# The start of a gated cross-attention and mixture-of-experts kernel: first loads split and put in another order, and products of a constant operand on TensorE in pair 0

## The chip, the cores and the metric

The kernel runs on one core of a Trainium2 chip. The metric is the device time of one execution in microseconds; three runs of the kernel before have a median of 242.53 us (242.36 to 243.3). The trace is of one more execution, taken by the profiler.

## The reference

x is 16 x 128 x 256 in float32, the context has the same shape. The program computes, with D = 256, 16 heads and 16 experts:

```
x = x + tanh(g_xattn) * xattn(layernorm(x), ctx)
x = x + tanh(g_ffn)   * moe(layernorm(x))

xattn(q_in, kv):
    q    = feature_map(q_in @ Wq.T)            # where(x > 0, x + 1, exp(x))
    gate = sigmoid(q_in @ Wg.T + bg)
    k, v = split(kv @ Wkv.T);  k = feature_map(k)
    per head: summary = k.T @ v;  z = 1 / (q . sum(k) + eps)
    return ((q @ summary) * z * gate) @ Wo.T

moe(x):   shared expert silu(x @ sw1) @ sw2, and a router (sigmoid scores,
          2 of 4 groups, 2 of 16 experts, normalised weights) with
          experts silu(x @ w1[e]) @ w2[e]
```

## The kernel before

The 2,048 rows are worked on in 16 blocks of 128, two blocks a pair, so that there are 8 pairs. The attention runs pair by pair in a software pipeline over the engines. Every engine has its own program, and semaphores order them; there is no planner, the order of each engine's program is written out by hand.

For a pair, TensorE transposes the normalised rows (`transpose_first`, L1193), projects the context to keys and values (`project`, L1202), projects queries and gate (`project_q_gate`, L1254), sums keys times values (`summarize`, L1276), and multiplies queries with the masked summary (`attend`, L1287). ACT copies and applies exponentials (`front`, L655; `back`, L687), DVE forms the features, the mask and the quotient (`step_of_pair`, L976), POOL computes the scale of the normalisation (`norm_scale`, L504) and splits weights and context into high and low parts (`split_weight`, L532) that pairs 2 to 7 multiply instead of whole float32. Pairs 0 and 1 use whole float32. Routing runs among the last pairs; rows are then sent to a table in DRAM, the shared expert is computed, and 47 tiles of 128 rows pass through the experts (from L1439), are scattered, read back and added.

What matters here is the start. Two hardware queues carry the first loads. SP's queue issues, in this order, the context of pair 0 (256 KB), the whole wkv (512 KB), x of pairs 1 and 2 (512 KB), wg (256 KB) and the rest of x (1,280 KB) (L393 to L397); then a loop over pairs 1 to 7 waits until `project` of the pair before is done and issues the next context and a part of the expert weights (L411 to L415). ACT's queue issues x of pair 0, the constants (351 KB: identity, head mask, ones, tables), wq, the bias bg, the two gate scalars spread over all partitions, wo and the router's weights (L617 to L624). POOL starts with three small memsets (L499 to L501) and then waits for the statistics of pair 0.

On TensorE the order of pair 0 is: wait for wkv (L1309), `project`, wait for all constants, transposes, wait for wq and wg, `project_q_gate`, `summarize`, `attend`, then pair 1. `project` for pairs 0 and 1 is four float32 matmuls of 512 columns, which stand in the trace as eight records. On ACT, after the normalisation of pair 0, come the wait for bias and gates (L649), the tanh of the gates and the wait for two small-constant steps of DVE (L651); the copy of the transposed rows (xnT, L662) stands behind them. DVE copies its constants (L1019 to L1034), waits for bias and gates (L1035), takes the statistics of pair 1 (L1037 to L1041) and then begins `step_of_pair(0)`.

Of the kernel before, what the change touches and what calls it, by code (L numbers as in the profile page):

```python
# [58 lines left out]
def moe_block_kernel(nc, x, ctxT, g_xattn, g_ffn, wqT, wgT, bg, wkvT, woT, gate_wT, w1, w2, sw1, sw2,  # L59
# [33 lines left out]
    with ExitStack() as ctx:  # L93
# [67 lines left out]
        dest = sb("dest", [P, TOPK * B])  # L161
        xnT = sb("xnT", [P, KC, TOK])
# [119 lines left out]
        s_cst = sem("consts_loaded")  # L282
        s_x0 = sem("x_first_loaded")
# [3 lines left out]
        s_wkv = sem("wkv_loaded")  # L287
# [7 lines left out]
        s_setup = sem("small_constants_ready")  # L295
        s_tanh = sem("tanh_gates_ready")
# [95 lines left out]
        def _(sp):  # L392
            sp.dma_start(ctx_sb[:, :, :], ctxT_v[:, :, 0:TOK]).then_inc(s_ctx, 16)  # L393
            sp.dma_start(wkv_sb[:, :, :], wkvT.rearrange("(k p) n -> p k n", p=P)).then_inc(s_wkv, 16)
            sp.dma_start(x_all[:, 2:6, :], x_v[:, 2:6, :]).then_inc(s_x, 16)
            sp.dma_start(wg_sb[:, :, :], wgT.rearrange("(k p) n -> p k n", p=P)).then_inc(s_wg, 16)
# [101 lines left out]
        def _(pool):  # L498
            nc.gpsimd.memset(minus_one[:, :], -1.0).then_inc(s_all_sent, 1)  # L499
            nc.gpsimd.memset(eps[:, :], LN_EPS)  # L500
            nc.gpsimd.memset(minus_half[:, :], -0.5).then_inc(s_half, 1)  # L501
            pool.wait_ge(s_half, 1)
# [29 lines left out]
            def split_weight(n):  # L532
                whole, hi, lo, loaded = ((wkv_sb, wkv_hi, wkv_lo, s_wkv), (wq_sb, wq_hi, wq_lo, s_wq),
                                         (wg_sb, wg_hi, wg_lo, s_wg))[n]
                pool.wait_ge(loaded, 16)
                high_part(whole[:, :, :], hi)
                pool.wait_ge(s_hi, n + 1)
                low_part(whole[:, :, :], hi, lo, s_w_lo)
# [77 lines left out]
        def _(act):  # L616
            act.dma_start(x_all[:, 0:2, :], x_v[:, 0:2, :]).then_inc(s_x0, 16)  # L617
            act.dma_start(cst[:, :], consts).then_inc(s_cst, 16)
            act.dma_start(wq_sb[:, :, :], wqT.rearrange("(k p) n -> p k n", p=P)).then_inc(s_wq, 16)
            act.dma_start(bg_sb[:, :], bg).then_inc(s_small, 16)  # L620
            act.dma_start(gates[:, 0:1], g_xattn.partition_broadcast(P)).then_inc(s_small, 16)
            act.dma_start(gates[:, 1:2], g_ffn.partition_broadcast(P)).then_inc(s_small, 16)
            act.dma_start(wo_sb[:, :, :], woT.rearrange("(k p) n -> p k n", p=P)).then_inc(s_wo, 16)
            act.dma_start(gw_sb[:, :, :], gate_wT.rearrange("(k p) n -> p k n", p=P)).then_inc(s_gw, 16)  # L624
# [26 lines left out]
            act.wait_ge(s_setup, 2)  # L651

# [34 lines left out]
            def back(i, first):  # L687

                if not first:
                    act.wait_ge(s_q, i)  # L690
                act.wait_ge(s_q_ps, i + 1)
                nc.scalar.activation(q_exp[:, :], ps_q[:, :], ACT.Exp)
                nc.scalar.activation(q_relu[:, :], ps_q[:, :], ACT.Relu).then_inc(s_qpart, 1)

                if not first:
                    act.wait_ge(s_a, i)
                act.wait_ge(s_g_ps, i + 1)
                for c in range(KC):
                    last = nc.scalar.activation(g_tanh[:, c, :], ps_g[:, c * TOK:(c + 1) * TOK], ACT.Tanh,
                                                bias=half_bg[:, c:c + 1], scale=0.5)  # L700
                last.then_inc(s_g, 1)
# [111 lines left out]
        def _(dve):  # L813
# [198 lines left out]

            dve.wait_ge(s_x0, 16)
# [176 lines left out]
        def _(pe):  # L1190
# [11 lines left out]
            def project(i, first):  # L1202
# [4 lines left out]
                for t in range(2):  # L1207
                    for k in range(KC):
# [45 lines left out]
            def project_q_gate(i, first):  # L1254
# [4 lines left out]
                for w, bank, done in ((wq_sb, ps_q, s_q_ps), (wg_sb, ps_g, s_g_ps)):  # L1259
                    if bank is ps_g and not first:  # L1260
# [48 lines left out]
            pe.wait_ge(s_wkv, 16)  # L1309
# [26 lines left out]

            project(0, True)
            pe.wait_ge(s_cst, 16)
            transpose_first(0)
            pe.wait_ge(s_wq, 16)  # L1340
            pe.wait_ge(s_wg, 16)
            project_q_gate(0, True)
            pe.wait_ge(s_vones, 1)
            summarize(0)
            attend(0, True)
# [234 lines left out]
```

## Time and profile before

| what | value |
|---|---|
| median of 3 runs | 242.53 us (242.36 to 243.3) |
| the profiled execution | 243.38 us, its span 241.5 us |
| TensorE matmul busy | 219.6 us, 91% of the span |
| DVE, ACT, POOL busy | 146.3, 109.2, 127.8 us |
| read from and written to HBM | 22.41 and 14.73 MB |

The busy share of an engine is a mean over stages with different limits, and matmuls are pipelined, so that a busy TensorE need not run at its peak. The chain of waits follows the work that ended last back to its start. A load has two numbers: when it was issued, and how long after that its last part landed.

### The profile page before, as it was taken

What the parts mean: (1) busy time and instruction counts of PE and PEld (TensorE: products, weight loads), DVE (VectorE), ACT (ScalarE), POOL (GpSimd) and SP (SyncE); (2) the same over time, 40 slices, a digit from 0 to 9 for tenths busy, and PEclk for the clock granted to TensorE, in tenths of its full rate; (3) what the DMA queues carried; (4) which work ended last, traced back from release to release, by engine and by line L of the source; (5) the groups of instructions that cost most, each with busy time, mean ns of one, the idle gap of its engine ahead of it and who ended that gap; (6) DMA issues with size and microseconds to landing.
All of it is one profiled execution on the core that took longest, in us unless ns stands there. A gap on an engine that the chain in (4) does not pass through costs nothing.

```text
span 241.5 us, 4891 instructions
## 1 busy us (share of the span) xinstructions
PE 219.6 (91%) x1336; PEld 185.4 (77%) x1337; DVE 146.3 (61%) x436; ACT 109.2 (45%) x243; POOL 127.8 (53%) x169
## 2 busy tenths in 40 slices
PE   0788999999999799999999989999999999999950
PEld 0356799898989698965766779999899989989930
DVE  1425274646689976995886964444454566657760
ACT  0345458484848284806774443333333333333300
POOL 0964152526272476735677783655544566555560
PEclk9999999999999999999999999999999999999995
DMA  6794415050505057111023787856554676696331
GB/s 203 237 328 125 117 50 143 21 166 0 163 3 163 1 166 228 56 57 67 31 101 112 217 261 192 238 177 193 173 175 144 197 218 195 193 299 206 104 110 41
DMA packets 33567, 35.44 MB, mean 147 GB/s; under 512 B 4566, under 2 KB 31112, under 8 KB 33547
## 3 DMA queue, kind: packets, MB, share of 16 engines
q1 hardware_dynamic: 26912, 24.58, 35.3%
q0 software_dynamic: 3792, 8.43, 9.7%
q10 hardware_dynamic: 2843, 2.19, 2.9%
q8 instruction: 10, 0.16, 0.3%
q14 instruction: 10, 0.08, 0.1%
HBM read 22.41 MB, written 14.73 MB: 154 GB/s over the span
## 4 chain that ended last, share of the span: by engine, by line
PE 66%; DVE 10%; DMA 8%; POOL 6%; issue 4%; SPq 2%; POOLq 1%; ACT 0%; DVEq 0%; ACTq 0%
PE ps_nd L1454 11%; PE ps_o L1472 8%; PE ps_g L1472 8%; PE ps_o L1272 4%; PE ps_kv L1209 4%; POOL sent_rows L572 4%; PE ps_kv L1463 4%; DMA wkv_sb<-in_wkvT 3%; DMA sent_rows<-pay,slot_u 3%; PE ps_kv L1283 2%; PE ps_kv L1220 2%; PE ps_t L1444 2%; PE ps_q L1444 2%; PE ps_q L1232 2%; PE ps_g L1232 2%
## 5 line engine op out<-in xcount | busy, mean ns | idle before, releaser
L605 POOL DMA_INDIRECT expert_out<-y_sb,xg x47 | 49.1, 1044 | 37.1 <-DVE y_sb L1164 35.6
L1454 PE MATMUL ps_nd<-w_sb,xnT 128*128 (+1 forms) x188 | 35.8, 313 | 0.7 <-ACT xnT L792 0.7
L572 POOL DMA_INDIRECT sent_rows<-pay,slot_u x28 | 30.2, 1080 | 11.7 <-issue 6.4
L1156 DVE COPY xn<-ps_kv 88x256 f32<-88x256 f32 x47 | 19.7, 419 | 17.0 <-PE ps_kv L1463 17.0
L1454 PEld LDWEIGHTS ps_nd<-w_sb,xnT 128*128 128x128 f32 x188 | 28.2, 190 | 1.0 <-ACT early L739 0.9
L1472 PE MATMUL ps_o<-w_sb,xn 88*128 (+1 forms) x96 | 24.8, 381 | 0.0
L1472 PE MATMUL ps_g<-w_sb,xn 88*128 (+1 forms) x92 | 23.8, 380 | 0.0
L530 POOL TENSOR_TENSOR ctx_lo<-ctx_sb,ctx_hi 128x512 fp32r<-128x512 f32 x6 | 7.7, 1285 | 25.9 <-ACT ctx_hi L637 25.9
L799 ACT ACTIVATE h_sb<-ps_nd 128x176 f32<-128x176 f32 x47 | 14.9, 317 | 12.6 <-PE ps_nd L1454 12.6
L1164 DVE TENSOR_SCALAR y_sb<-ps_o,xg 128x256 f32<-128x256 f32 x24 | 11.6, 484 | 11.8 <-PE ps_o L1472 11.8
L792 ACT COPY xnT<-ps_q 128x256 f32<-128x256 f32 x24 | 8.9, 372 | 21.6 <-PE ps_q L1444 21.6
L792 ACT COPY xnT<-ps_t 128x256 f32<-128x256 f32 x23 | 8.6, 373 | 21.3 <-PE ps_t L1444 21.3
L1164 DVE TENSOR_SCALAR y_sb<-ps_g,xg 128x256 f32<-128x256 f32 x23 | 11.1, 484 | 11.5 <-PE ps_g L1472 11.5
L1463 PE MATMUL ps_kv<-cst,h_sb 128*88 128x128 f32 x94 | 17.9, 273 | 0.0
L1472 PEld LDWEIGHTS ps_o<-w_sb,xn 88*128 88x128 f32 x96 | 16.3, 190 | 1.7 <-issue 0.4
L1209 PE MATMUL ps_kv<-wkv_sb,ctx_sb 128*128 128x512 f32 x16 | 10.3, 803 | 7.7 <-DMA wkv_sb<-in_wkvT 7.7
L1472 PEld LDWEIGHTS ps_g<-w_sb,xn 88*128 88x128 f32 x92 | 15.6, 190 | 1.5 <-issue 0.3
L509 POOL TENSOR_TENSOR less_mean<-mv,minus_one 128x2 f32<-128x2 f32 x16 | 3.1, 197 | 24.4 <-DVE mv L824 23.4
L630 ACT ACTIVATE pay<-x_all,shift,rstd (+1 forms) x16 | 8.8, 594 | 15.5 <-POOL shift L514 15.5
L1272 PE MATMUL ps_o<-wo_sb,q_space 128*128 128x256 f32 x64 | 15.6, 387 | 0.0
L1395 PE MATMUL ps_nd<-w_sb,kv_space 88*128 88x256 f32 x64 | 14.8, 382 | 0.0
L835 DVE SCALAR_TENSOR_TENSOR kv_space<-kv_space 128x512 f32<-128x512 f32 x8 | 5.5, 692 | 15.2 <-ACT kv_space L670 15.1
(194 smaller groups left out, 513.7 us busy)
## 6 DMA issues: line engine op xcount, KB each, us to landing
xg<-sent_rows SPq DMA_DIRECT2D x47, 129.0 KB, 2.5
w_sb<-in_w SPq DMA_DIRECT2D x32, 176.0 KB
early<-expert_out SPq DMA_DIRECT2D x16, 256.0 KB, 3.6
ctx_sb<-in_ctxT SPq DMA_DIRECT2D x8, 256.0 KB, 2.7
out_x<-x_all SPq DMA_DIRECT2D x8, 256.0 KB, 3.3
sent_rows<-pad_row SPq DMA_DIRECT2D x12, 129.0 KB, 3.2
early<-in_x SPq DMA_DIRECT2D x1, 1280.0 KB, 15.0
expert_out<-y_sb,xg POOLq DMA_INDIRECT x47, 3.5
```

The source lines that it names most:

```text
L572: pool.indirect_dma_start(sent_rows, bass.IndirectOffsetOnAxis(ap=slot_u[:, k, b:b + 1], axis=0), row, None).then_inc(s_sent[k][chunk], 16)
L605: pool.indirect_dma_start(expert_out, bass.IndirectOffsetOnAxis(ap=xg[:, t % RING, D:D + 1].bitcast(U32), axis=0), y_sb[:, t % YRING, :], ...
L792: nc.scalar.copy(xgT[:, u % 2, :], ps_xT[u % 2]).then_inc(s_xT, 1)
L799: nc.scalar.activation(h_sb[:, u % 2, :], ps_h[u % 2], ACT.Silu).then_inc(s_h, 1)
L1156: V.tensor_copy(hT[:, u % 2, :], ps_hT[u % 2]).then_inc(s_hT, 1)
L1164: V.tensor_scalar(y_sb[:, y_slot, :], ps_y[u % 2], xg[:, slot, D + 1:D + 2], None, ALU.mult).then_inc(s_y, 1)
L1209: last = mm(ps_kv[:, 512 * t:512 * t + 2 * D], ctx_sb[:, k, t * P:(t + 1) * P], wkv_sb[:, k, :], start=(k == 0), stop=(k == KC - 1))
L1272: last = mm(ps_o[:, t * D:(t + 1) * D], aT[:, k, t * P:(t + 1) * P], wo_sb[:, k, :], start=(k == 0), stop=(k == KC - 1))
L1395: last = mm(ps_down[h][:, t * D:(t + 1) * D], hsT[:, g % 2, n, rows], w2_sb[:, at:at + D], start=(n == 0), stop=(n == 1))
L1454: last = mm(ps_h[u % 2], xgT[:, u % 2, k * P:(k + 1) * P], w1_sb[:, bass.ds(e * (KC * HID) + k * HID, HID)], start=(k == 0), stop=(k == KC ...
L1463: last = nc.tensor.transpose(ps_hT[u % 2][:, h * P:(h + 1) * P], h_sb[:, u % 2, h * HH:(h + 1) * HH], ident)
L1472: last = mm(ps_y[u % 2], hT[:, u % 2, h * P:(h + 1) * P], w2_sb[:, bass.ds(e * (2 * D) + h * D, D)], start=(h == 0), stop=(h == 1))
```

## The change

The context of pair 0 and x of pair 0 stay first on SP's and ACT's queues. wkv is loaded in two halves, one on each queue, with a semaphore each. wq and wg follow on SP's queue, then x of pairs 1 and 2; SP then waits for wg and issues wo, the router's weights and the rest of x. The identity is loaded apart from the other constants, behind the second half of wkv on ACT's queue. The bias and the two gates are issued by POOL, on its own queue, after its memsets. `project` of pair 0 goes through the halves in its outer loop and waits for each; the transposes wait for the identity alone. A new operand of ones (128 x 256) is set by DVE first of all; TensorE multiplies it with itself, into a bank that is written anew before it is read: six products of 256 columns ahead of `project`, two ahead of `project_q_gate` and two ahead of `attend`. ACT's wait for the small constants moves from ahead of the first copy to ahead of the gate's tanh.

```diff
--- before.py
+++ after.py
@@ -159,6 +159,7 @@
         pad_row = sb("pad_row", [P, ROW])
         region = sb("region", [P, E])
         dest = sb("dest", [P, TOPK * B])
+        idle = sb("idle", [P, TOK])
         xnT = sb("xnT", [P, KC, TOK])
 
         kv_space = sb("kv_space", [P, 4 * 2 * D])
@@ -280,11 +281,12 @@
 
 
         s_cst = sem("consts_loaded")
+        s_ident = sem("identity_loaded")
         s_x0 = sem("x_first_loaded")
         s_x = sem("x_of_pairs_1_and_2_loaded")
         s_x_late = sem("x_rest_loaded")
         s_ctx = sem("ctx_loaded")
-        s_wkv = sem("wkv_loaded")
+        s_wkv = [sem(f"wkv_loaded_{k}") for k in range(KC)]
         s_wq = sem("wq_loaded")
         s_wg = sem("wg_loaded")
         s_wo = sem("wo_loaded")
@@ -293,6 +295,7 @@
         s_w = sem("expert_weights_loaded")
         s_vones = sem("ones_columns_set")
         s_setup = sem("small_constants_ready")
+        s_idle = sem("idle_operand_set")
         s_tanh = sem("tanh_gates_ready")
 
         s_ln1 = [sem(f"ln1_{n}") for n in ("stats", "aggr", "var")]
@@ -391,9 +394,14 @@
         @block.sync
         def _(sp):
             sp.dma_start(ctx_sb[:, :, :], ctxT_v[:, :, 0:TOK]).then_inc(s_ctx, 16)
-            sp.dma_start(wkv_sb[:, :, :], wkvT.rearrange("(k p) n -> p k n", p=P)).then_inc(s_wkv, 16)
+            sp.dma_start(wkv_sb[:, 0, :], wkvT[0:P, :]).then_inc(s_wkv[0], 16)
+            sp.dma_start(wq_sb[:, :, :], wqT.rearrange("(k p) n -> p k n", p=P)).then_inc(s_wq, 16)
+            sp.dma_start(wg_sb[:, :, :], wgT.rearrange("(k p) n -> p k n", p=P)).then_inc(s_wg, 16)
             sp.dma_start(x_all[:, 2:6, :], x_v[:, 2:6, :]).then_inc(s_x, 16)
-            sp.dma_start(wg_sb[:, :, :], wgT.rearrange("(k p) n -> p k n", p=P)).then_inc(s_wg, 16)
+
+            sp.wait_ge(s_wg, 16)
+            sp.dma_start(wo_sb[:, :, :], woT.rearrange("(k p) n -> p k n", p=P)).then_inc(s_wo, 16)
+            sp.dma_start(gw_sb[:, :, :], gate_wT.rearrange("(k p) n -> p k n", p=P)).then_inc(s_gw, 16)
             sp.dma_start(x_all[:, 6:B, :], x_v[:, 6:B, :]).then_inc(s_x_late, 16)
 
             w1_v = w1_sb[:, :].rearrange("p (e k n) -> p e k n", e=EXPERTS, k=KC)
@@ -499,6 +507,9 @@
             nc.gpsimd.memset(minus_one[:, :], -1.0).then_inc(s_all_sent, 1)
             nc.gpsimd.memset(eps[:, :], LN_EPS)
             nc.gpsimd.memset(minus_half[:, :], -0.5).then_inc(s_half, 1)
+            pool.dma_start(bg_sb[:, :], bg).then_inc(s_small, 16)
+            pool.dma_start(gates[:, 0:1], g_xattn.partition_broadcast(P)).then_inc(s_small, 16)
+            pool.dma_start(gates[:, 1:2], g_ffn.partition_broadcast(P)).then_inc(s_small, 16)
             pool.wait_ge(s_half, 1)
 
             def norm_scale(n, mv, less_mean, var, rstd, shift, aggregated, widened, scaled, done, normed):
@@ -530,9 +541,10 @@
                 nc.gpsimd.tensor_tensor(lo[:, :, :], whole, hi[:, :, :].bitcast(F32), ALU.subtract).then_inc(done, 1)
 
             def split_weight(n):
-                whole, hi, lo, loaded = ((wkv_sb, wkv_hi, wkv_lo, s_wkv), (wq_sb, wq_hi, wq_lo, s_wq),
-                                         (wg_sb, wg_hi, wg_lo, s_wg))[n]
-                pool.wait_ge(loaded, 16)
+                whole, hi, lo, parts = ((wkv_sb, wkv_hi, wkv_lo, s_wkv), (wq_sb, wq_hi, wq_lo, [s_wq]),
+                                        (wg_sb, wg_hi, wg_lo, [s_wg]))[n]
+                for loaded in parts:
+                    pool.wait_ge(loaded, 16)
                 high_part(whole[:, :, :], hi)
                 pool.wait_ge(s_hi, n + 1)
                 low_part(whole[:, :, :], hi, lo, s_w_lo)
@@ -615,13 +627,9 @@
         @block.scalar
         def _(act):
             act.dma_start(x_all[:, 0:2, :], x_v[:, 0:2, :]).then_inc(s_x0, 16)
-            act.dma_start(cst[:, :], consts).then_inc(s_cst, 16)
-            act.dma_start(wq_sb[:, :, :], wqT.rearrange("(k p) n -> p k n", p=P)).then_inc(s_wq, 16)
-            act.dma_start(bg_sb[:, :], bg).then_inc(s_small, 16)
-            act.dma_start(gates[:, 0:1], g_xattn.partition_broadcast(P)).then_inc(s_small, 16)
-            act.dma_start(gates[:, 1:2], g_ffn.partition_broadcast(P)).then_inc(s_small, 16)
-            act.dma_start(wo_sb[:, :, :], woT.rearrange("(k p) n -> p k n", p=P)).then_inc(s_wo, 16)
-            act.dma_start(gw_sb[:, :, :], gate_wT.rearrange("(k p) n -> p k n", p=P)).then_inc(s_gw, 16)
+            act.dma_start(wkv_sb[:, 1, :], wkvT[P:2 * P, :]).then_inc(s_wkv[1], 16)
+            act.dma_start(cst[:, 0:P], consts[:, 0:P]).then_inc(s_ident, 16)
+            act.dma_start(cst[:, P:], consts[:, P:]).then_inc(s_cst, 16)
 
             def norm(i, rows, out, rstd, shift, ready, done):
 
@@ -648,8 +656,6 @@
             first_norm(0)
             act.wait_ge(s_small, 48)
             nc.scalar.activation(tg[:, :], gates[:, :], ACT.Tanh).then_inc(s_tanh, 1)
-            act.wait_ge(s_setup, 2)
-
             kv_v = ps_kv[:, :].rearrange("p (t n) -> p t n", t=2)
 
             def front(i, first, split, norm_too=False):
@@ -692,8 +698,7 @@
                 nc.scalar.activation(q_exp[:, :], ps_q[:, :], ACT.Exp)
                 nc.scalar.activation(q_relu[:, :], ps_q[:, :], ACT.Relu).then_inc(s_qpart, 1)
 
-                if not first:
-                    act.wait_ge(s_a, i)
+                act.wait_ge(s_a, i) if not first else act.wait_ge(s_setup, 2)
                 act.wait_ge(s_g_ps, i + 1)
                 for c in range(KC):
                     last = nc.scalar.activation(g_tanh[:, c, :], ps_g[:, c * TOK:(c + 1) * TOK], ACT.Tanh,
@@ -1010,6 +1015,7 @@
                     dve.wait_ge(s_x2, i)
                     stats(lambda t: rows_of(x2_all, i - 1, t), stats2, s_ln2)
 
+            nc.vector.memset(idle[:, :], 1.0).then_inc(s_idle, 1)
             dve.wait_ge(s_x0, 16)
             stats(lambda t: rows_of(x_all, 0, t), stats1, s_ln1)
             dve.wait_ge(s_ln1[0], 1)
@@ -1204,8 +1210,10 @@
                 pe.wait_ge(s_ctx, 16 * (i + 1))
                 if not first:
                     pe.wait_ge(s_sk, i)
-                for t in range(2):
-                    for k in range(KC):
+                for k in range(KC):
+                    if first:
+                        pe.wait_ge(s_wkv[k], 16)
+                    for t in range(2):
                         last = mm(ps_kv[:, 512 * t:512 * t + 2 * D], ctx_sb[:, k, t * P:(t + 1) * P], wkv_sb[:, k, :],
                                   start=(k == 0), stop=(k == KC - 1))
                 last.then_inc(s_kv_ps, 1)
@@ -1257,6 +1265,8 @@
                 if not first:
                     pe.wait_ge(s_qpart, i)
                 for w, bank, done in ((wq_sb, ps_q, s_q_ps), (wg_sb, ps_g, s_g_ps)):
+                    if first:
+                        pe.wait_ge(s_wq if bank is ps_q else s_wg, 16)
                     if bank is ps_g and not first:
                         pe.wait_ge(s_g, i)
                     for c in range(KC):
@@ -1306,7 +1316,6 @@
                                                    a_tok[:, t, k * P:(k + 1) * P], ident)
                 last.then_inc(s_aT_ps, 1)
 
-            pe.wait_ge(s_wkv, 16)
             def logits(j):
 
                 pe.wait_ge(s_xn2T, j + 1)
@@ -1334,14 +1343,22 @@
                     mm(ps_upto[:, part * E:].rearrange("p (g e) -> p g e", e=E), ones_b[:, :],
                        chosen[:, b:b + 1, :].to_broadcast([P, OUTS - part, E]), start=(b == 0), stop=(b == B - 1))
 
+
+            pe.wait_ge(s_idle, 1)
+
+            def idle_products(n):
+                for _ in range(n):
+                    mm(ps_o[:, 0:TOK], idle[:, 0:P], idle[:, :], start=True, stop=True)
+
+            idle_products(6)
             project(0, True)
-            pe.wait_ge(s_cst, 16)
+            pe.wait_ge(s_ident, 16)
             transpose_first(0)
-            pe.wait_ge(s_wq, 16)
-            pe.wait_ge(s_wg, 16)
+            idle_products(2)
             project_q_gate(0, True)
             pe.wait_ge(s_vones, 1)
             summarize(0)
+            idle_products(2)
             attend(0, True)
             pe.wait_ge(s_wo, 16)
             pe.wait_ge(s_gw, 16)
```

## Rows read from the trace of the kernel before

**Rows 1.** The page's chain that ended last, share of the span by engine.

```profile
PE 66%; DVE 10%; DMA 8%; POOL 6%; issue 4%; SPq 2%; POOLq 1%; ACT 0%; DVEq 0%; ACTq 0%
```

**Rows 2.** Chain of waits, 0 to 40 us: start us, us, what.

```profile
1.26 6.39 DMA wkv_sb<-in_wkvT
...
7.69 6.70 PE ps_kv L1209 x8
14.38 0.45 PE ps_t L1198 x4
...
15.65 1.97 PE ps_q L1264 x8
...
19.34 0.94 PE ps_kv L1283 x8
...
21.27 1.17 PE ps_nd L1295 x8
...
22.88 3.44 PE ps_kv L1209 x8
```

**Rows 3.** Timeline, TensorE's weight loads: start us, us, instruction, idle before.

```profile
12.97 0.34 PEld L1209 LDWEIGHTS ps_kv<-wkv_sb,ctx_sb 128*128 128x128 f32 x1 [0.52 <-issue]
...
13.79 0.14 PEld L1198 LDWEIGHTS ps_t<-cst,xn 128*128 128x128 f32 x1 [0.48 <-issue]
```

**Rows 4.** Windows: stretch, length, busy by engine, PEclk, DMA share, GB/s.

```profile
7.00:8.00 1.00, 0.31 (x1) 0.32 (x2) 0.75 (x6) 0.42 (x1) 0.69 (x3) 1.00 1.09 375
8.00:9.00 1.00, 1.00 (x2) 0.48 (x2) 1.00 (x1) 0.67 (x2) 1.00 (x1) 1.00 0.77 223
9.00:10.00 1.00, 1.00 (x2) 0.38 (x2) 1.00 (x5) 0.00 (x0) 0.92 (x2) 1.00 0.43 90
10.00:11.00 1.00, 1.00 (x2) 0.34 (x1) 0.24 (x2) 0.00 (x0) 1.00 (x1) 1.00 0.49 142
...
16.00:17.00 1.00, 1.00 (x6) 0.89 (x5) 0.40 (x1) 0.97 (x3) 0.92 (x2) 1.00 0.98 301
```

**Rows 5.** Waits of the whole span: us in total, times, longest.

```profile
PE ps_nd L1295 <- issue: 2.2, 2, 1.7
```

**Rows 6.** Windows near the end of the span.

```profile
230.00:233.00 3.00, 2.47 (x12) 1.51 (x10) 1.83 (x6) 0.00 (x0) 2.19 (x3) 1.00 0.48 149
...
235.00:236.00 1.00, 0.00 (x0) 0.00 (x0) 0.00 (x0) 0.00 (x0) 0.00 (x0) 0.81 0.64 205
```

**Rows 7.** Timeline, 0 to 26 us, the other engines.

```profile
3.92 0.53 ACTq L622 DMA_DIRECT2D gates<-in_g_ffn  x1
...
4.94 0.75 DVE L819 BATCH_NORM_STATS2 stats<-early 128x6 f32<-128x256 f32 x2 [4.94 <-DMA early<-in_x]
...
6.13 0.19 POOL L509 TENSOR_TENSOR less_mean<-mv,minus_one 128x2 f32<-128x2 f32 x1 [5.23 <-DVE mv L824]
...
7.58 1.09 ACT L630 ACTIVATE xn<-early,shift,rstd 128x256 f32<-128x256 f32 x2 [0.67 <-POOL shift L514]
...
9.91 0.27 DVE L1032 MEMSET pad_row<- 128x258 f32 x1
...
13.07 0.20 ACT L650 ACTIVATE tg<-gates 128x2 f32<-128x2 f32 x1 [4.41 <-DMA gates<-in_g_ffn]
...
13.15 0.75 DVE L819 BATCH_NORM_STATS2 stats<-early 128x6 f32<-128x256 f32 x2
...
16.60 0.69 DVE L835 SCALAR_TENSOR_TENSOR kv_space<-kv_space 128x512 f32<-128x512 f32 x1 [2.39 <-ACT kv_space L670]
```

**Rows 8.** DMA issues of 0 to 30 us: KB each, us to landing.

```profile
wkv_sb<-in_wkvT SPq DMA_DIRECT2D x1, 512.0 KB, 6.4
...
cst<-in_consts ACTq DMA_DIRECT2D x1, 351.0 KB, 5.9
...
gates<-in_g_ffn ACTq DMA_DIRECT2D x1, 0.5 KB, 9.1
```

**Rows 9.** The page's costliest groups: busy, mean ns | idle before.

```profile
L572 POOL DMA_INDIRECT sent_rows<-pay,slot_u x28 | 30.2, 1080 | 11.7 <-issue 6.4
```

## The prediction

> **What bounds the kernel now.** I read the page's chain of waits first, then the same chain in order of time, the waits of the first 30 us, the DMA issues, the windows of 1 us and the timeline. The span is 241.5 us inside an execution of 243.38 us; the runs have a median of 242.53 us. TensorE has 66% of the chain that ended last [rows 1], and the chain starts with a load: wkv, issued at 1.26, landed 6.39 us later, at 7.64, and only then do the eight records of `project` for pair 0 begin [rows 2]. From there every step hangs on the one before: transposes to 14.83, the copy of xnT on ACT, q and gate from 15.65, the summary, DVE's mask, `attend`, and pair 1's `project` from 22.88 [rows 2]. So a microsecond won ahead of 14.83 moves all that follows, if what follows is fed in time.
>
> Two things are to be seen in this start. TensorE does nothing before 7.69. And the eight records of `project` take 6.70 us there, 3.44 us for pair 1 [rows 2]. The weight loads among them say the same: 0.34 us for one at 12.97, 0.14 us for one of the same size at 13.79 [rows 3]. That is TensorE's lower level (1.2 GHz) against the upper one (2.4 GHz), and the rise lies between 12.97 and 13.79, some 6.1 us after the first product. The column PEclk says 1.00 for this stretch too [rows 4], so I go by the durations there. Once up, the clock stayed: a rest of 1.7 us later in the run [rows 5] did not lower it; it fell in the microsecond from 235 (mean 0.81), after an engine without products since 232.5 [rows 6].
>
> **The idle products and the memset.** The memset of the idle operand (128x256) is about the 0.27 us of a 128x258 one on DVE, which otherwise waits for x until 4.94 [rows 7]; it is hidden, and if x came at once it would cost its 0.27. The engines start near 0.8, so the products can begin at about 1.1. Each has half the columns of a `project` matmul. Those are four, of two records each, so one idle product is 6.70 / 8 = 0.84 us at the lower level and 0.43 at the upper; six of them are 5.0 us, to about 6.2. They are free if wkv lands after that; if it landed at 5.5 they would cost 0.7. The two products ahead of q and gate (0.86 us) lie in the wait for xnT, 14.83 to 15.65 [rows 2], which is 0.82: I charge 0.1. The two ahead of `attend` lie between the summary's end at 20.28 and 21.27, which is 0.99: nothing; without that cover, 0.86.
>
> **The first loads.** Before, ctx, x0, wkv and the constants (256 + 256 + 512 + 351 KB, by their shapes in the code) had landed by 7.64 [rows 8] with part of wq. After, wkv is halved over two queues, and only the identity's 64 KB and pieces of wq stand beside it. Without the 351 KB at the 375 GB/s of that time [rows 4] it is 0.96 us earlier, 6.7; with half of wq (0.35 us) off too, 6.3. That is the early end. The late end comes from the small loads (bias and gates, 4 and 8 bytes a partition). They stand on ACT's queue now, and the second gate load took 9.1 us to land, until 13.0 [rows 7, 8]. While they were in flight, the queues together fell from 375 to 223, 90 and 142 GB/s in three successive microseconds [rows 4], though x of pairs 1 and 2 and wg waited on the other queue. That is (152 + 285 + 233) / 375 = 1.8 us of moving lost. After the change POOL issues them from 0.9 on, so this stretch can fall on ctx and wkv: 8.1. I take the middle, 7.2, since the first small packets cannot be out before POOL has issued them and part of the loss then falls behind wkv; the old landing, 7.64, lies inside the bounds.
>
> The rule that speaks against this move is in the Trainium skill, "DMA: Bandwidth & Descriptors", section "Issuing engines are not separate DMA queues": whichever engine issues, the transfers run on the same 16 engines and interleave. The slow stretch agrees, as loads of SP's queue suffered from ACT's. By that rule alone the late end would hold, and the time would be 240.6.
>
> **POOL.** Three issues stand ahead of the first normalisation there. An issue was 1.08 us in the mean where POOL issues now (indirect ones [rows 9]): from 0.9, where POOL's memsets end, to 4.1. Bounds: 0.53 each, as for a gate's load on ACT [rows 7], to 2.4; 2 each, to 6.9. POOL's first work waits for DVE until 6.13 [rows 7], so 2 us are spare; at the slow end `xn` would be 0.8 later than 8.67, when TensorE is still in `project`. Cost 0.
>
> **The waits.** ACT's wait for bias and gates (4.4 us, ended 13.07 [rows 7]) stays ahead of xnT's copy; it was hidden by the slow `project` and is now due by 11.1. With issues ending at 4.1 and a landing some 5 us later I cost it at nothing, and keep its bad case as a rival. The wait for the small constants moves behind q's activations. DVE takes the statistics of pair 1 at 13.15, 0.4 us of small steps behind them, and the key features at 16.60 for 0.69 [rows 7]; these are needed ahead of the summary, which moves from 19.34 to 15.7, so by 15.0. Behind wkv's landing stand wq, wg, the other constants and x of pairs 1 and 2 (256 + 256 + 287 + 512 KB, 1.34 MB): 3.6 us at 375 GB/s, so that x is there at 10.8, and at 12.6 with 1.8 for the small loads; DVE is then free at 13.8 at the latest: hidden, 1.2 us to spare. SP waits for wg, then issues wo, the router's weights and the rest of x; queued behind are the ctx of pair 1 and the expert weights. x of pairs 1 and 2 (1.4 us of moving) stands between, so the queue does not run dry. wo + rest of x + ctx of pair 1 are 1.8 MB, at the 301 GB/s of 16 to 17 [rows 4] 6.0 us: 17 if they begin at 11. Pair 1 wants that ctx at 22.88 - 3.6 = 19.3. Two microseconds are spare. Splitting the loop of `project` by k changes no count. POOL waits for two semaphores of wkv instead of one: nothing, it waits for the constants anyhow.
>
> **The sum.** wkv at 7.2, clock up by then (products since 1.1, plus the 6.1 seen before, is 7.2): `project` 7.2 + 3.44 = 10.65, transposes 0.45 to 11.1 instead of 14.83: -3.73. Plus 0.1: -3.6, so 239.8 for an execution like the profiled one. The median of the runs is 0.85 lower; if that is a clock that rose earlier in them, they gain 0.85 less, 2.8: 239.7. Both ways 239.7.
>
> **The rivals.**
> - The products do not have the clock up when wkv lands (they end at 6.2, and 1 us of rest lies before 7.2): `project` takes 6.7 again, 7.2 to 13.9, 0.5 earlier than now; about 242.1. For it: one rise in the trace says little on where the next one falls. Against: the rest of 1.7 us did no harm [rows 5]. Chance 0.17. The Trainium skill, "TensorE: Matmul & The Clock Gate", Part 1, says that the point of the rise differs between runs of one kernel; the one execution in this trace cannot show that.
> - ACT's wait for bias and gates takes over: third issue at 3.0, landing 9.1 us later as now, 12.1, then tanh and xnT at 12.4 instead of 11.2: 1.2 lost, 240.9. Chance 0.08.
> - Slower: the small loads on POOL's queue come first and hold up wkv and ctx by the whole slow stretch of 3 us. From 6.3 that is 9.3; TensorE has then rested 3.1 us, like the rest from 232.5 after which the lower level came [rows 6], and `project` runs 9.3 to 16.0, 1.6 late: 244.1. It decides from a landing of 8.9 with a low clock. For it, the 90 GB/s; against it, that these loads are issued after ctx and x0. Chance 0.07.
> - The start is shorter but the gain does not arrive (rest of x or ctx of pair 1 late by 2 us or more, or a later DMA): 242. Chance 0.05. Against: the expert weights and every later ctx are issued only when TensorE has finished a `project`, so they move with it.
>
> **How the numbers follow.** The forecast, 239.7, has 0.63; with landings from 6.3 to 8.1 its own range is 238.7 to 240.7. The range for 8 in 10, 238.3 to 242.3, takes in the low clock and the wait of ACT; the slower rival stays out. About 0.5%, 1.2 us, is what a measurement of this kernel can tell from no change. Faster by more: 0.63, a quarter of 0.17, most of 0.08: 0.74. Within: 0.19. Slower: 0.07.
>
> **What would show it.** Right: products from about 1.1; `project` starting near 7.2 and taking about 3.4; transposes ending near 11; pair 1's `project` near 19.3 and taking 3.4. Wrong: a first `project` of 6 us or more; ctx or wkv landing after 8.5; ACT's tanh of the gates after 11; TensorE waiting for ctx of pair 1, DVE for x; or an equal shift at 20 us that is gone by 100.

## The result, and the profile after

The changed kernel takes 244.48 us in the median (243.11 to 245.96), the kernel before 242.50 us on the same chip (242.25 to 243.62). The ratio is 1.0083, with a 95% interval of 1.0048 to 1.0117: slower by 2.0 us, where 239.7 and a range of 238.3 to 242.3 had been forecast. **The prediction was wrong, in sign as well as in size.** The profiled execution took 244.64 us with a span of 242.8; the profiled one of before took 243.38 with 241.5. The two traces therefore explain 1.3 us; the other 0.7 lies in how the executions of the two kernels spread. Of the 1.3, 0.7 is there when pair 1's `project` starts, and 1.0 when the last pair's does (95.16 against 94.13). The ratios leave out executions in a slower state, of which there were two in all, both of the kernel without products (245.9 and 246.3 us).

First the page's chain that ended last, for the changed kernel, by engine. It answers to [rows 1].

```profile
PE 70%; DVE 10%; DMA 6%; issue 5%; POOL 5%; ACT 1%; POOLq 1%; DVEq 0%
```

TensorE's share has risen and the loads' has fallen, as one would want of this change; what is new is 5% of "issue". The chain of the changed kernel in order of time (start us, us, what) shows where that is; it answers to [rows 2].

```profile
2.66 8.29 DMA gates<-in_g_ffn
10.95 0.02 issue
10.98 0.20 ACT tg L658
11.18 0.48 ACT xnT L668
11.66 0.04 issue
11.71 1.99 PE ps_q L1274 x8
13.70 1.73 PE ps_g L1274 x8
15.43 3.09 issue
18.52 1.18 PE ps_kv L1293 x8
19.70 1.71 PE ps_o L1351 x4
21.40 1.75 PE ps_nd L1305 x8
23.16 0.44 PE ps_t L1204 x4
23.59 3.43 PE ps_kv L1217 x8
```

q starts at 11.71 instead of 15.65 [rows 2]: 3.9 us have been won up to there. Then TensorE rests for 3.09 us between gate and summary. Behind the rest the summary takes 1.18 instead of 0.94 and `attend` 1.75 instead of 1.17, and the two products, which had a gap of 0.99 to hide in, take 1.71. That is 3.09 + 0.24 + 0.72 + 0.58 = 4.6 us given back: pair 1's `project` starts at 23.59, 0.71 later than before.

What TensorE waits for in those 3 us stands in the timeline of the changed kernel, TensorE, DVE and POOL together (start us, us, instruction, idle before).

```profile
6.19 3.60 PE L1217 MATMUL ps_kv<-wkv_sb,ctx_sb 128*128 128x512 f32 x8
...
11.43 0.23 DVE L1026 CAST ones_b<-cst 128x128 bf16<-128x128 f32 x1 [5.27 <-DMA cst<-in_consts]
11.47 1.93 POOL L538 TENSOR_TENSOR wkv_hi<-wkv_sb,cst 128x1024 fp32r<-128x1024 f32 x1 [3.78 <-DMA cst<-in_consts]
...
11.57 1.92 DVE L1027 CAST tri_b<-cst 128x128 bf16<-128x128 f32 x1
...
13.48 2.37 POOL L541 TENSOR_TENSOR wkv_lo<-wkv_sb,wkv_hi 128x1024 fp32r<-128x1024 f32 x1
13.56 2.38 DVE L1031 COPY head_mask<-cst 128x128 f32<-128x128 f32 x1
...
16.55 0.17 DVE L1042 TENSOR_SCALAR half_bg<-bg_sb 128x2 f32<-128x2 f32 x1
...
16.62 0.75 DVE L824 BATCH_NORM_STATS2 stats<-early 128x6 f32<-128x256 f32 x2
...
17.72 0.69 DVE L840 SCALAR_TENSOR_TENSOR kv_space<-kv_space 128x512 f32<-128x512 f32 x1
...
18.52 1.18 PE L1293 MATMUL ps_kv<-v_sb,kv_space 128*128 128x136 f32 x8 [3.09 <-issue]
```

The summary needs DVE's key features, and these end at 18.41. DVE is late twice over. The constants come at 11.4 (they had come at 7.2). And two of its copies of constants last as long as POOL's two halves of the split of wkv beside them: the cast of `tri_b` ends 0.09 us behind `wkv_hi`, the copy of `head_mask` 0.09 behind `wkv_lo`. The two copies take 4.3 us together. In the kernel before, where both ran ahead of POOL's split, they took 0.23 and 0.21:

```profile
7.39 0.23 DVE L1021 CAST tri_b<-cst 128x128 bf16<-128x128 f32 x1
...
7.69 0.21 DVE L1025 COPY head_mask<-cst 128x128 f32<-128x128 f32 x1
```

The windows of the changed kernel (stretch, length, busy by engine, PEclk, DMA share, GB/s) show both the late constants and the clock. They answer to [rows 4].

```profile
4.00:5.00 1.00, 1.00 (x4) 0.82 (x3) 0.00 (x0) 0.07 (x1) 0.00 (x0) 1.00 1.04 378
...
7.00:8.00 1.00, 1.00 (x4) 0.47 (x3) 0.00 (x0) 0.28 (x1) 0.61 (x2) 1.00 0.41 122
8.00:9.00 1.00, 1.00 (x4) 0.48 (x3) 0.00 (x0) 0.82 (x2) 0.00 (x0) 1.00 0.50 160
...
19.00:20.00 1.00, 1.00 (x8) 0.91 (x8) 0.68 (x3) 0.00 (x0) 0.84 (x3) 0.77 1.04 341
20.00:21.00 1.00, 1.00 (x4) 0.59 (x2) 0.79 (x3) 0.79 (x2) 1.00 (x2) 0.50 1.10 328
21.00:22.00 1.00, 1.00 (x5) 0.95 (x5) 0.09 (x2) 0.31 (x1) 0.92 (x2) 0.50 1.03 246
```

The queues fall from 378 to 122 and 160 GB/s at 7 to 9: the slow stretch of 8 to 11 in [rows 4], now ahead of the constants. And after the rest the granted clock goes to 0.50, the lower of the two levels, from 19.5 to 23. The DMA issues of the changed kernel (KB each, us to landing) give the loads, against [rows 8].

```profile
cst<-in_consts ACTq DMA_DIRECT2D x1, 287.0 KB, 9.1
...
wkv_sb<-in_wkvT SPq DMA_DIRECT2D x1, 256.0 KB, 4.6
wkv_sb<-in_wkvT ACTq DMA_DIRECT2D x1, 256.0 KB, 5.1
...
gates<-in_g_ffn POOLq DMA_DIRECT2D x1, 0.5 KB, 8.3
```

wkv is faster by over a microsecond, the constants slower by three, though they are 64 KB smaller.

### The profile page after: what moved, and what is told of

Same layout as the page of the kernel before. It is cut to its first block, busy times and chain, and to the rows that moved or that the text cites. A ratio compares the mean times of both kernels' runs of the same rounds, so it can differ in the third digit from the quotient of the medians.

```text
span 242.8 us, 4934 instructions
## 1 busy us (share of the span) xinstructions
PE 224.8 (93%) x1356; PEld 190.7 (79%) x1357; DVE 148.7 (61%) x437; ACT 109.3 (45%) x243; POOL 130.4 (54%) x172
## 4 chain that ended last, share of the span: by engine, by line
PE 70%; DVE 10%; DMA 6%; issue 5%; POOL 5%; ACT 1%; POOLq 1%; DVEq 0%
PE ps_nd L1471 12%; PE ps_o L1489 8%; PE ps_g L1489 8%; PE ps_nd L1412 6%; PE ps_o L1282 4%; PE ps_kv L1480 4%; DMA gates<-in_g_ffn 3%; PE ps_kv L1399 3%; DMA sent_rows<-pay,slot_u 3%; PE ps_kv L1293 3%; PE ps_q L1461 2%; PE ps_t L1324 2%; PE ps_t L1461 2%; PE ps_g L1240 2%; PE ps_q L1240 2%
## 5 line engine op out<-in xcount | busy, mean ns | idle before, releaser
L804 ACT ACTIVATE h_sb<-ps_nd 128x176 f32<-128x176 f32 x47 | 14.9, 317 | 12.6 <-PE ps_nd L1471 12.6
L1170 DVE TENSOR_SCALAR y_sb<-ps_g,xg 128x256 f32<-128x256 f32 x23 | 11.1, 484 | 12.1 <-PE ps_g L1489 12.1
L520 POOL TENSOR_TENSOR less_mean<-mv,minus_one 128x2 f32<-128x2 f32 x16 | 3.7, 231 | 19.2 <-DVE mv L829 18.1
L1412 PEld LDWEIGHTS ps_nd<-w_sb,kv_space 88*128 88x128 f32 x64 | 11.9, 190 | 2.5 <-issue 0.8
```

What stands on the lines that cost most here:

```text
L804: nc.scalar.activation(h_sb[:, u % 2, :], ps_h[u % 2], ACT.Silu).then_inc(s_h, 1)
L1170: V.tensor_scalar(y_sb[:, y_slot, :], ps_y[u % 2], xg[:, slot, D + 1:D + 2], None, ALU.mult).then_inc(s_y, 1)
L1412: last = mm(ps_down[h][:, t * D:(t + 1) * D], hsT[:, g % 2, n, rows], w2_sb[:, at:at + D], start=(n == 0), stop=(n == 1))
```

## The experiments

All start from the changed kernel unless it says otherwise. A ratio is to the kernel before, on the same chip.

**POOL's order alone: the scale of pair 1 ahead of the split of wkv.** The theory: DVE is late because POOL's split holds its copies. The rival: it is late because the constants are.

```diff
             pool.wait_ge(s_cst, 16)
-            split_weight(0)
             first_rstd(1)
+            split_weight(0)
```

> The changed kernel with one swap on POOL: the scale of pair 1 ahead of the split of wkv, so that POOL does not work while DVE copies its constants. Theory A with the stretch put down to POOL: DVE's copies take 2 us instead of 5.2 (11.4 to 13.4), key features at about 14.9, summary at 15.6, clock stays, time 240.6. If POOL is not why the copies are long: DVE ends at 16.6 again, 244.5. If the split of weights becomes late for pair 2: a wait of TensorE near 34, time between.

Measured 241.43 us, ratio 0.9965 (0.9938 to 0.9993). The timeline, DVE and TensorE, with POOL's order changed:

```profile
10.66 0.22 DVE L1027 CAST tri_b<-cst 128x128 bf16<-128x128 f32 x1
...
10.95 0.22 DVE L1031 COPY head_mask<-cst 128x128 f32<-128x128 f32 x1
...
13.23 0.69 DVE L840 SCALAR_TENSOR_TENSOR kv_space<-kv_space 128x512 f32<-128x512 f32 x1
...
14.25 1.09 PE L1293 MATMUL ps_kv<-v_sb,kv_space 128*128 128x136 f32 x8
...
19.39 1.98 PE L1217 MATMUL ps_kv<-wkv_sb,ctx_sb 128*128 128x512 f32 x4 [1.20 <-DMA ctx_sb<-in_ctxT]
```

The same two copies take 0.22 us with POOL out of the way, with the constants still late (10.5). The key features are there 4.5 us earlier, the summary starts at 14.25, the clock does not fall, and the swap of two calls turns 2.0 us of loss into a gain of 0.9. So the hold is a cause: without it the late constants alone lose nothing against the kernel before. What ends last now is the ctx of pair 1, which lands at 19.34.

**DVE's order alone: key features ahead of the copies.** The statistics of pair 1 and the key features go ahead of the constant copies, the mask behind the key features.

```diff
-            nc.vector.tensor_copy(ones_b[:, :], const("ones"))
...
             stats(lambda t: rows_of(x_all, 1, t), stats1, s_ln1)
...
-            step_of_pair(0)
...
+            step_of_pair(0, early=set_head_mask)
+            nc.vector.tensor_copy(ones_b[:, :], const("ones"))
...
```

> The changed kernel with DVE's order turned: bias, statistics of pair 1 and the key features come first, the head mask behind the key features, all other constant copies behind pair 0. Theory A (DVE's constant work, late because the constants land at 11.4 and stretched because POOL splits weights at the same time, keeps the key features back to 17.7, so that TensorE rests 3.1 us before the summary and falls to its lower level): key features at about 14.3, summary at 15.5, no fall of the clock, pair 1's project near 19.5 instead of 23.6, time 240.4 (244.5 - 4.1). Rival B (the added products and the new order of loads cost by themselves): 244.5, no change. Rival C (x of pairs 1 and 2, landing at 13.0, is what holds DVE): key features not before 16, time 243 or more.

Measured 241.82 us, ratio 0.9982 (0.9960 to 1.0004): better than the change, short of what was expected. The timeline of this kernel says why.

```profile
12.85 2.36 POOL L541 TENSOR_TENSOR wkv_lo<-wkv_sb,wkv_hi 128x1024 fp32r<-128x1024 f32 x1
...
13.43 2.33 DVE L840 SCALAR_TENSOR_TENSOR kv_space<-kv_space 128x512 f32<-128x512 f32 x1
```

The key features start at 13.43 and are then themselves held until POOL's instruction ends, 2.33 us instead of 0.69. An order of DVE's own that leaves POOL where it is moves the hold to another instruction.

**The gates from 128 addresses.** The gate loads read one address 128 times, once for each partition. Here they read one value from each of 128 rows instead; the values are then 1.0, so the true gates are left out.

```diff
-            pool.dma_start(gates[:, 0:1], g_xattn.partition_broadcast(P)).then_inc(s_small, 16)
+            pool.dma_start(gates[:, 0:1], consts[:, CL["ones"][0]:CL["ones"][0] + 1], allow_slow_non_contiguous=True).then_inc(s_small, 16)
...
```

> The changed kernel with the two gate scalars read from 128 different rows of the constants (value 1.0) instead of 128 times from one address; sizes, counts and queue are the same. It leaves the true gate values out. If reading one address 256 times is what slows all queues: no slow stretch from 6.5 to 9, the constants land near 8.5 instead of 11.4, DVE is through its copies by about 13.5, time 241. If small packets as such slow the queues: constants at 11.4 again, 244.5.

Measured 241.30 us, ratio 0.9957 (0.9937 to 0.9976), as expected. The windows of this kernel:

```profile
7.00:8.00 1.00, 1.00 (x3) 0.38 (x2) 0.00 (x0) 0.89 (x2) 0.08 (x1) 1.00 1.04 380
8.00:9.00 1.00, 1.00 (x4) 0.43 (x3) 0.27 (x2) 0.41 (x2) 0.23 (x1) 1.00 1.08 364
```

and the DMA issue of the constants (KB, us to landing):

```profile
cst<-in_consts ACTq DMA_DIRECT2D x1, 287.0 KB, 6.4
```

380 and 364 GB/s where it was 122 and 160: the slow stretch comes from where the gates are read, 128 times one address, not from the size or the number of the packets, which are the same. (Whether it must be the very same address, or the same small place in memory, this edit does not separate.) The constants land 2.7 us earlier. POOL still holds DVE's copies (1.92 and 2.39 us), and still the kernel gains: earlier constants alone are enough as well.

**The small loads back on ACT, behind the constants.** This undoes one part of the change and leaves the rest.

```diff
-            pool.dma_start(bg_sb[:, :], bg).then_inc(s_small, 16)
-            pool.dma_start(gates[:, 0:1], g_xattn.partition_broadcast(P)).then_inc(s_small, 16)
...
             act.dma_start(cst[:, P:], consts[:, P:]).then_inc(s_cst, 16)
+            act.dma_start(bg_sb[:, :], bg).then_inc(s_small, 16)
+            act.dma_start(gates[:, 0:1], g_xattn.partition_broadcast(P)).then_inc(s_small, 16)
...
```

> The changed kernel with one part undone: bias and the two gates are issued by ACT again, now behind the constants, instead of by POOL. Theory: the constants land near 8.7 as with the gates from other addresses, the slow stretch comes behind them; DVE is through its copies by 13.9 (POOL still splits beside it), the gates land near 12 and hold ACT's copy of xnT to 12.3, q begins at 12.9, the summary near 16.8 instead of 18.5, pair 1's project near 20.5 to 21: 242.0 to 242.5. If the place of the small loads does not matter: 244.5.

Measured 240.75 us, ratio 0.9931 (0.9898 to 0.9964), better than expected. Its windows:

```profile
7.00:8.00 1.00, 1.00 (x3) 0.38 (x2) 0.00 (x0) 0.82 (x2) 0.15 (x1) 1.00 1.09 355
8.00:9.00 1.00, 1.00 (x4) 0.51 (x3) 0.64 (x2) 0.27 (x1) 0.60 (x1) 1.00 0.81 215
9.00:10.00 1.00, 1.00 (x8) 0.69 (x7) 1.00 (x1) 0.00 (x0) 1.00 (x1) 1.00 0.59 189
```

The slow stretch is there, but at 8 to 10, behind the constants (landed 8.34). The gates are not late for it: ACT's tanh runs at 10.27 instead of 10.98. POOL still holds DVE's copies (1.92 and 2.38 us). So this one part, the place of the three small loads (on POOL's queue from the start, or on ACT's behind the constants), makes the difference between a gain of 1.7 us and a loss of 2.0.

**Both together:** the small loads on ACT and POOL's scale first.

> The changed kernel with two edits together: the small loads back on ACT's queue behind the constants, and POOL's scale of pair 1 ahead of its split of wkv. Theory (two separate causes): constants near 8.4, DVE's copies done by 10 instead of 13.5 because POOL holds none of them, statistics of pair 1 near 10.5, the summary near 14.3 instead of 15.9; pair 1's project then starts at 18.5 to 19.3, with ctx of pair 1 as the next bound: 240.0 us. Rival (the gain of one edit takes in the other's): pair 1 at 19.6 as with the first edit alone, 240.75 us.

Measured 240.61 us, ratio 0.9902 (0.9869 to 0.9936). DVE's copies are done at 10.1 and none is held, as the theory said; yet the ratio is only 0.003 under that of the small loads alone, within both intervals, which is what the rival had. The chain of this kernel names what ended last, and the timeline how long TensorE waited for it.

```profile
10.68 8.68 DMA ctx_sb<-in_ctxT
19.36 0.04 issue
19.41 3.70 PE ps_kv L1217 x8
```

```profile
19.41 3.70 PE L1217 MATMUL ps_kv<-wkv_sb,ctx_sb 128*128 128x512 f32 x8 [0.45 <-DMA ctx_sb<-in_ctxT]
```

The ctx of pair 1 lands at 19.36, as it did at 19.34 with POOL's order alone. TensorE waited 0.45 us for it and would else have begun pair 1 near 19.0, against 19.61 with the small loads alone: the work ahead of pair 1 left little more to win. So the two causes are real but not additive. By the ratios, against 1.0083, the removal of the one is worth 0.0152 (3.7 us), of the other 0.0118 (2.9 us), of both 0.0181 (4.4 us). Why the ctx took 8.7 us to land here and 7.0 with the small loads alone (issued at 10.7 and 10.6) the traces do not show; the clock also rose later in this execution, at 7.29.

**Without the ten products**, with POOL's order as in the change and with the scale first. The edit takes out the three calls of `idle_products`.

> The changed kernel without any of the ten constant products. Theory A: project of pair 0 at the lower level from 6.4 to 13.0, q and gate to 17.8, summary still at 18.5 by DVE, but the clock has just risen and stays, and nothing stands ahead of attend: pair 1's project near 21.2, time about 242.3. So in this arrangement the products lose some 2 us. If the products do bring their gain to the end: 246 or more.

> POOL's swap alone, without the ten constant products. Theory: once DVE and POOL are out of the way, the products' gain arrives: without them project of pair 0 runs at the lower level from 6.1 to about 12.5, summary near 17.5, pair 1's project at 21.0 instead of 19.4: 243.0 against 241.4 with them. If the products are worth nothing there either: 241.4.

Measured 243.49 us, ratio 1.0060 (1.0029 to 1.0091), and 241.94 us, ratio 0.9992 (0.9962 to 1.0022). Neither is the time that was expected. In the runs the loads of the change are slower than before without any products too. The trace of that kernel does not show this loss: its span is 240.8 against 241.5, and pair 1 starts 0.8 us ahead of the kernel before; what its other executions lost stays open. In it `project` took 6.27 us from 5.95, since the clock rose only at 11.18; pair 1's `project` started at 22.11 all the same, earlier than the 23.59 with products, since DVE's copies, and POOL's scale and DVE's mask behind them, were the bound. By the ratios the products cost 0.6 us where DVE is held (1.0083 against 1.0060) and bring 0.7 where it isn't (0.9965 against 0.9992); with these intervals neither is told from nothing.

**The products alone:** seven of them in the kernel before, ahead of its first `project`.

```diff
...
+            pe.wait_ge(s_idle, 1)
+            for _ in range(7):
+                mm(ps_o[:, 0:TOK], idle[:, 0:P], idle[:, :], start=True, stop=True)
+            pe.wait_ge(s_wkv, 16)
             project(0, True)
```

> The kernel before with seven constant products ahead of project and nothing else changed. Theory: project at the upper level, 7.7 to 11.2, but ACT's copy of xnT then waits for bias and gates until 13.07, so that q begins at 14.0 instead of 15.65: 1.6 less than the profiled execution, about 241.4 in the median. If the copy did not wait: 239.6. If the products bring nothing: 242.5.

Measured 242.88 us, ratio 1.0018 (0.9988 to 1.0048): no change. The products did their work, as the timeline of this kernel shows, and ACT then waited.

```profile
7.62 3.70 PE L1212 MATMUL ps_kv<-wkv_sb,ctx_sb 128*128 128x512 f32 x8 [1.19 <-DMA wkv_sb<-in_wkvT]
...
12.92 0.20 ACT L652 ACTIVATE tg<-gates 128x2 f32<-128x2 f32 x1 [4.61 <-DMA gates<-in_g_ffn]
```

`project` took 3.70 us instead of 6.70, but xnT's copy stands behind the tanh of the gates, so q starts at 13.85: 1.8 of 3 us arrive. Pair 1 starts 1.27 earlier than before and the span is 0.3 shorter. At the last pair's `project` 0.9 of this is left (93.19 against 94.13), at the end of the last product 0.2 (232.23 against 232.47): it goes in the routing and the experts, a stretch that takes between 137.7 and 139.4 us in the thirteen traces of this case. One trace's span therefore says little on a microsecond won in pair 0, and why the ten runs show nothing of the 0.9 stays open.

**Holding the clock:** seven more products ahead of the first summary, in TensorE's rest.

```diff
             pe.wait_ge(s_vones, 1)
+            idle_products(7)
             summarize(0)
```

> The changed kernel with seven more constant products in TensorE's rest ahead of the first summary; DVE's lateness stays. Theory: the summary stays at 18.5, the clock does not fall, the two products and attend take 0.9 us each instead of 1.7, pair 1's project at 22.8 instead of 23.6: 243.5, 1 us below the changed kernel. If the fall of the clock costs nothing: 244.5.

Measured 243.80 us, ratio 1.0056 (1.0037 to 1.0075). The clock did not fall, and `attend` took 1.16 us. Pair 1 started at 22.04; the constants landed some 0.6 earlier in this execution, so not all of the 1.55 is the clock's. In the ratios it is 0.7 us (1.0083 against 1.0056), with intervals that overlap, so that the size of this part is not shown. It points the same way that of the changed kernel's eight executions the shortest, 243.11, is the one with a mean granted clock as high as in the trace of before (0.988; the others 0.977 to 0.983). With the clock held 1.4 us of the loss remain: the fall of the clock is the smaller part, and the wait for DVE the larger.

**Two versions that go further.** The first has POOL's scale of pair 1 ahead, and the gates on POOL's queue behind the scale of pair 2, with their tanh and `half_tg` as late as their readers allow.

```diff
-            pool.dma_start(gates[:, 0:1], g_xattn.partition_broadcast(P)).then_inc(s_small, 16)
...
+            first_rstd(1)
             split_weight(0)
-            first_rstd(1)
             split_weight(1)
             first_rstd(2)
+            pool.wait_ge(s_small, 16)
+            pool.dma_start(gates[:, 0:1], g_xattn.partition_broadcast(P)).then_inc(s_small, 16)
...
             ctx_high(2)
+            act.wait_ge(s_small, 48)
+            nc.scalar.activation(tg[:, :], gates[:, :], ACT.Tanh).then_inc(s_tanh, 1)
...
```

> The changed kernel with POOL's swap of the second experiment, and the two gate loads issued by POOL behind the scale of pair 2 (their tanh and its half move behind pair 1's work on ACT and ahead of the first residual on DVE). Theory: without the gates in the first loads the constants land near 8.7 and ctx of pair 1 near 17.4 instead of 19.3, the summary begins at 14.1 and pair 1's project at 17.5 instead of 19.4: 240.0. If late gates hold up ctx of pair 2 or the residual of pair 0: 241.4 or more.

Measured 240.37 us, ratio 0.9920 (0.9889 to 0.9951), a span of 237.7, pair 1 at 19.00. Its timeline still shows one hold:

```profile
13.39 1.89 POOL L536 TENSOR_TENSOR wkv_hi<-wkv_sb,cst 128x1024 fp32r<-128x1024 f32 x1
...
13.71 2.12 DVE L848 SCALAR_TENSOR_TENSOR q_space<-q_space 128x512 f32<-128x512 f32 x1 [1.38 <-ACT q_space L698]
```

The second moves all three splits behind the scale of pair 2, to take this hold away too.

> The best version so far (240.4) with POOL's three splits of weights all behind the scale of pair 2, so that POOL is quiet until DVE has masked the summary of pair 0. Theory: the query features take 0.7 us instead of 2.1, the mask comes at 15.2 instead of 16.5, pair 1's project near 17.6 (its ctx lands about then) instead of 19.0: 239.2. If the splits then come late for pair 2, or slow DVE in pair 1 by as much: 240.4 or more.

Measured 240.88 us, ratio 0.9924 (0.9900 to 0.9949): the first of the two expected times, 239.2, did not come; the second, with the splits late for pair 2, did. DVE was held nowhere in pair 0 and pair 1's `project` started a microsecond earlier, but the splits then ran from 19.2 to 28 on POOL, and pair 2's q started no earlier (34.54 against 34.45). POOL has become the chain. By their intervals the first version, the small loads on ACT, and these together with POOL's new order are not told apart. All three beat both kernels, and of them the small loads on ACT alone need the fewest edits.

## Why the prediction was wrong, step by step

- **The idle products and the memset: right ahead of `project`.** Products from 1.20 (forecast 1.1). The granted clock rose at 5.88, earlier than the 7.2 assumed; over all kernels with products at 1.2 the rise came between 4.7 and 7.3. The rival in which `project` meets the lower level did not come in the changed kernel; in the kernel with the latest rise, with both edits together, `project` met it from 6.47 to 7.29 and took 4.01 us for 3.60. The two products ahead of `attend`, charged with nothing, cost 0.72.
- **The first loads: earlier than forecast for wkv, wrong for what came behind.** wkv landed at 5.86 and 6.39, near the early end of 6.3 and not at the 7.2 of the sum; `project` took 3.60 and the transposes ended at 10.06 (forecast 11.1). The slow stretch of the small loads was seen in [rows 4] and given to ctx and wkv. It fell behind them, on the constants, and these had no term of their own in the sum. The rule of the Trainium skill weighed here, "DMA: Bandwidth & Descriptors", section "Issuing engines are not separate DMA queues", agrees with this trace in another place than I put it: a load of ACT's queue, 287 KB, took 9.1 us beside two of 0.5 KB on POOL's, and 6.4 once those read 128 addresses.
- **POOL: right.** Its issues took 0.74, 0.58 and 0.56 us and ended at 3.2; nothing waited for them.
- **The waits: the step that failed.** Its terms, one by one:
  - "DVE is then free at 13.8 at the latest: hidden, 1.2 us to spare" counted the statistics of pair 1 from the landing of x. Ahead of them on DVE stand the copies of the constants, and so the wait for these: they were left out. They ran from 11.43 to 16.55, and the key features ended at 18.41, 3.4 us after the 15.0 at which they were needed. (x itself landed at 13.0, behind the 12.6 given as the latest; that alone would still have been in time.)
  - POOL "waits for the constants anyhow: nothing". It does, and so its split starts at the same instant as DVE's copies, 11.47 beside 11.43, and holds them for 4.3 us. The experiment on POOL's order is the proof: 0.22 us each without it.
  - "ACT's wait for bias and gates … I cost it at nothing": the tanh was at 10.98 and xnT's copy done at 11.66, while the transposes had ended at 10.06. By the 0.82 us between transposes and q of the kernel before, q could have started at 10.9 and started at 11.71: the wait cost 0.8. It does not show in the sum, as wkv was a microsecond ahead of its forecast.
  - The ctx of pair 1 was put at 17. In the changed kernel it was issued at 13.43, took 8.1 us and landed at 21.5, 2.2 behind the 19.3 at which it was wanted; the wait for DVE hid this, and without that wait pair 1 would still have been late. In the two kernels where it is the bound it lands at 19.3. So the "two microseconds" to spare were none.
- **The sum: wrong by this step.** Up to q it is within 0.3 us, by luck: 1.0 us won by the early wkv and 0.8 lost by ACT's wait for the gates, neither of them in the sum, nearly cancel. From there 3.09 us of rest and 1.5 us of slower work behind it are what it did not have: 4.6, less 0.3, is the 4.3 us between pair 1's forecast 19.3 and its 23.59.
- **The rivals.** None of them set the time. The condition of the last one came true, the ctx of pair 1 4.5 us behind the 17 of the forecast, but the wait for DVE stood ahead of it. The slower one had the right cause, the small loads ahead of the rest, and a clock lowered by a rest of 3.1 us, but at the wrong place: its rest was ahead of `project`, with wkv late, and it needed a landing after 8.9. That the time it gave, 244.1, is near the measured one is no merit of its mechanism.

**The hold could be read in the trace of before.** Its timeline, POOL and DVE:

```profile
7.78 1.89 POOL L527 TENSOR_TENSOR wkv_hi<-wkv_sb,cst 128x1024 fp32r<-128x1024 f32 x1 [0.23 <-DMA wkv_sb<-in_wkvT]
...
7.83 1.87 DVE L1026 COPY head_mask<-cst 128x8 f32<-128x8 f32 x1
```

A copy of 128x8 that takes 1.87 us, while one of 128x128 ahead of it took 0.21, ends with POOL's instruction. I had passed over it, since at that time DVE had nothing urgent behind it. The Trainium skill states the rule, "SBUF — State Buffer", section "Who interferes with whom": DVE's copies and casts in the mode that uses both ports, and its instructions with two inputs in SBUF, share a pair of ports with GpSimd, and whichever starts second is blocked until the first has finished. The traces here agree: casts and copies (0.22 to 1.92, 0.22 to 2.38), two SBUF inputs (0.69 to 2.33), and POOL's own small steps behind DVE's key features (less_mean at 17.73 in the changed kernel took 0.74 instead of 0.20). It spoke against this change as much as the rule on queues did.

## What to carry to other kernels

When a stage is shortened, list every instruction that stands ahead of the new deadline on each engine's own queue, with what releases it, and not only the one that the stage waits for: here eleven small instructions, done 2.8 us before DVE's next work in the old order, became the path. When one load releases both DVE and POOL, ask which of them is urgent and put the other's long instruction behind it. And a tiny load can be the dearest in the list: look at what all queues move while it is in flight, and issue it behind whatever must not be late.

## What the runs showed of the hardware

- While two loads of 0.5 KB that read one address 128 times each were in flight, all queues together moved 122 and 160 GB/s from 7 to 9; with the same loads from 128 rows it was 380 and 364.
- DVE and POOL hold each other for whole instructions, in the sizes given above; with the products alone a step of 128x16 with one input on DVE (`region`), 0.16 us in the changed kernel, took 2.32 beside POOL's split. The statistics on DVE were not seen held: two took 0.75 us at 12.36 in the second experiment, beside POOL's split, and 0.75 at 16.62 in the changed kernel, with POOL at rest.
- The column PEclk reads 1.00 from the start of every span, also while the first products ran at the lower level: four records of one form took 1.88 us at 19.52, where the column says 0.50, and 1.03 at 10.06; the first twelve took 5.0, from 1.20 to 6.19. Before the first rise durations are the better witness.
- A rest of 3.09 us, between two stretches of products, was followed by the lower level, from 19.5 for 3.4 us; the rests of other kernels in pair 0 after the rise, up to 2.10 us (ahead of q, with the products alone), were not.
